# v's products last in a unit, three-term denominators in four blocks, mask awaited by key tile, in a pre-norm attention layer

**Trace summary.** How to read it: one execution, slowest core, us unless ns; L and a number is a source line. 1 busy time by engine, 2 the same in 40 slices (tenths; PEclk the granted TensorE clock), 3 DMA queues, 4 the chain that set the end, 5 groups by cost and what they waited for, 6 DMA issues and landing times.

```text
span 2083.6 us, 40441 instructions
## 1 busy us (share of the span) xinstructions
PE 1932.5 (93%) x14336; PEld 776.5 (37%) x14336; DVE 1557.3 (75%) x1587; ACT 1478.1 (71%) x1765; POOL 1302.1 (62%) x581
## 2 busy tenths in 40 slices
PE   3799899998999999999999999999899998999977
PEld 2334344343344333443334333334333343444312
DVE  5688777878768787687867877778767787767773
ACT  3577786677867788668876778767777677866672
POOL 0377567556666567656667557666557566676574
PEclk8999999999999999999999999999999999999999
DMA  5433244342444324343351434424234332442302
GB/s 177 122 87 96 82 112 132 88 107 64 120 112 124 83 76 132 86 122 86 92 142 56 115 93 117 119 74 119 81 109 122 88 106 66 117 122 64 74 1 81
DMA packets 103222, 206.61 MB, mean 99 GB/s; under 512 B 11616, under 2 KB 11744, under 8 KB 103008
## 3 DMA queue, kind: packets, MB, share of 16 engines
q1 hardware_dynamic: 103008, 203.80, 35.2%
HBM read 153.43 MB, written 50.33 MB: 98 GB/s over the span
## 4 chain that ended last, share of the span: by engine, by line
PE 76%; DVE 7%; issue 6%; DMA 5%; ACT 2%; POOL 1%; SPq 1%; DVEq 0%; ACTq 0%; POOLq 0%
PE ps L694 20%; PE ps L681 19%; PE ps L654 15%; PE ps L705 10%; PE ps L668 7%; PE ps L661 6%; DVE ring L905 4%; DMA k_stack<-k_parts 2%; DMA k_parts<-k_part 1%; SPq L513 1%; DMA edges<-adjT 1%; ACT hT_hi L776 1%; DVE k_part L918 1%; POOL acc L1079 1%; ACT ring L770 1%
## 5 line engine op out<-in xcount | busy, mean ns | idle before, releaser
L905 DVE TENSOR_TENSOR ring<-ps,mask 128x1024 f32<-128x1024 f32 x1024 | 1234.6, 1219 | 435.7 <-PE ps L681 399.9
L770 ACT ACTIVATE ring<-ring 128x1024 f32<-128x1024 f32 x1024 | 1069.7, 1051 | 382.9 <-DVE ring L905 374.6
L1079 POOL TENSOR_TENSOR acc<-ring 128x1024 f32<-128x1024 f32 x256 | 604.1, 2371 | 730.2 <-ACT ring L770 729.4
L681 PE MATMUL ps<-q_stack,k_stack 128*128 128x512 f16 x2048 | 610.4, 382 | 85.2 <-DVE ring L905 61.4
L1079 POOL TENSOR_TENSOR acc<-acc,ring 128x1024 f32<-128x1024 f32 x256 | 617.6, 2432 | 0.0
L694 PE MATMUL ps<-ring,v_sb 128*32 128x512 f32 x4096 | 509.1, 604 | 0.0
L681 PEld LDWEIGHTS ps<-q_stack,k_stack 128*128 128x128 f16 x2048 | 157.1, 98 | 481.8 <-DVE ring L905 246.4
L694 PEld LDWEIGHTS ps<-ring,v_sb 128*32 128x32 f32 x4096 | 100.9, 109 | 252.3 <-issue 218.1
L705 PE MATMUL ps<-acc,ones 128*32 128x512 f32 x1024 | 139.8, 597 | 2.7 <-issue 2.6
L705 PE MATMUL ps<-ring,ones 128*32 128x512 f32 x1024 | 137.3, 592 | 0.0
L661 PE MATMUL ps<-wv_hi,hT_hi 128*128 128x128 f16 x1024 | 103.1, 219 | 3.2 <-DVE k_part L918 3.2
(11 more groups left out here) (80 smaller groups left out, 1593.4 us busy)
## 6 DMA issues: line engine op xcount, KB each, us to landing
x_in<-x SPq DMA_DIRECT2D x168, 256.0 KB, 2.7
edges<-adjT SPq DMA_DIRECT2D x128, 256.0 KB, 2.9
q_stack<-q_parts SPq DMA_DIRECT2D x128, 256.0 KB, 4.9
k_stack<-k_parts SPq DMA_DIRECT2D x128, 256.0 KB, 5.0
q_parts<-q_part SPq DMA_DIRECT2D x32, 512.0 KB, 2.7
k_parts<-k_part SPq DMA_DIRECT2D x32, 512.0 KB, 2.9
out<-x_in SPq DMA_DIRECT2D x56, 256.0 KB, 2.1
ring<-x SPq DMA_DIRECT2D x2, 1024.0 KB, 6.6
```

The source lines that it names most:

```text
L681: i = nc.tensor.matmul(ps_s(j)[:, hh, :], stack["k"][:, up % 2, h, kt * P:(kt + 1) * P], stack["q"][:, up % 2, h, half * HALF:(half + 1) * ...
L770: nc.scalar.activation(tile, tile, ACT.Exp, scale=SCALE / UP / UP).then_inc(s["prob_ready"], 1)
L905: nc.vector.tensor_tensor(ring[:, slot_of(kt, pair), :].rearrange("p (a n) -> p a n", n=HALF), ps_s(j), mask[:, kt:kt + 1, half * HALF:(ha ...
L1079: nc.gpsimd.tensor_tensor(acc[:, group, pair, :], first_of, ring[:, slot_of(kt, pair), :], ALU.add).then_inc(s["sum_done"], 1)
```

**Old kernel.**

| what | before |
|---|---|
| median of 3 runs | 2085.54 us |
| lowest, highest | 2085.31, 2088.58 us |
| profiled execution, its time | 2085.51 us |
| its span in the profile | 2083.6 us |
| TensorE (PE) busy | 1932.5 us (93%) |
| VectorE (DVE) busy | 1557.3 us (75%) |
| ScalarE (ACT) busy | 1478.1 us (71%) |
| GpSimd (POOL) busy | 1302.1 us (62%) |
| granted TensorE clock, mean | 0.989 |

**Reference program.**

```python
h = jnp.maximum(_layernorm(x, axis=-1), 0.0)
q, k, v = (heads(h @ W + b) for W, b in ((Wq, bq), (Wk, bk), (Wv, bv)))
scores = jnp.einsum('bhqd,bhkd->bhqk', q, k) / math.sqrt(32)
scores = jnp.where(adj[:, None] == 0, -jnp.inf, scores)
attn = jax.nn.softmax(scores, axis=-1)
out = jnp.einsum('bhqk,bhkd->bhqd', attn, v)          # heads joined again
x = x + out @ Wo + bo
```

**Patch.** Seven things are changed. The denominators have three terms, A (key tiles 0 to 3), B (4 to 6) and 7, and GpSimd adds five key tiles to others in a sweep where it added four. The blocks go from five (steps 6, 10, 14, 16, 18 of a sweep) to four (6, 10, 14, 18). The free steps reach to step 31 of a unit where they ended at 28. The norms' products stand between the two halves of v and are spread with the others, where they had a step of their own; in unit 0 the first half of v comes behind all five y, in unit 1 y 7 before the second half of q. In unit 1 steps 4, 8, 12 and 16 are counted twice in the list of free steps. VectorE waits for the mask of one key tile at a time, and ScalarE makes the mask's tiles at later steps. The queue's waits for x's statistics, ahead of reloading x, stand at steps of their own (`RELOAD_AT`). VectorE's waits for ring buffers are written anew for the new sums.

```diff
--- before.py
+++ after.py
@@ -281,37 +281,41 @@
 PROJ = [("q", 0), ("q", 1), ("k", 0), ("k", 1), ("v", 0), ("v", 1)]
 NORMS = ("n", 0)
 PIECES = {"q": 12, "k": 12, "y": 12, "v": 48, "t": 4, "n": 16}
-COST = {"q": 216, "k": 216, "y": 216, "v": 58, "t": 125, "n": 60}
-
-
-
-BLOCKS = {6: ("p0", "p1"), 10: ("p2", "p3", "dA"), 14: ("p4", "p5"), 16: ("p6", "dB", "d6"), 18: ("p7", "d7")}
-TERMS = "AB67"
+COST = {"q": 216, "k": 216, "y": 216, "v": 58, "t": 125, "n": 25}
+
+
+
+BLOCKS = {6: ("p0", "p1"), 10: ("p2", "p3"), 14: ("p4", "p5", "dA"), 18: ("p6", "dB", "p7", "d7")}
+TERMS = "AB7"
+
+SUMMED = {1: 0, 2: 2, 3: 4, 5: 6, 6: 8}
+SUMS = 10
+SUMMED_AT = {"A": 6, "B": 10}
 BUSY = {r % SWEEP for r in BLOCKS}
-SLOTS = [j for j in range(1, 29) if j % SWEEP not in BUSY]
+SLOTS = [j for j in range(1, 32) if j % SWEEP not in BUSY]
 
 STATS_AT = {(1, 13): 0, (1, 17): 1, (1, 20): 2, (1, 23): 3, (1, 24): 4, (1, 25): 5, (1, 27): 6, (1, 29): 7}
+RELOAD_AT = {(1, 14): 0, (1, 18): 1, (1, 21): 2, (1, 24): 3, (2, 0): 4, (2, 1): 5, (2, 2): 6, (2, 3): 7}
 MEANS_AT, RSTD_AT, SHIFT_AT = (1, 31), (2, 1), (2, 3)
 NORMALISE_AT = {(2, 5): 0, (2, 7): 1, (2, 9): 2, (2, 11): 3, (2, 23): 4, (2, 25): 5, (2, 27): 6, (2, 29): 7}
 T_AT = {(2, 19): 0, (2, 21): 1, (2, 23): 2, (2, 25): 3, (2, 27): 4, (2, 29): 5, (3, 1): 6, (3, 3): 7}
-SLOTS_OF = [SLOTS, SLOTS, [j for j in SLOTS if j <= 17], [j for j in SLOTS if j >= 5]]
-NORMS_AT = [29, 29, 18, 29]
-MASK_AT = {3: [17, 18, 20, 22, 24, 26, 28, 30], 0: [1, 3, 5, 7, 8, 9, 11, 13]}
+SLOTS_OF = [SLOTS, sorted(SLOTS + [4, 8, 12, 16]), [j for j in SLOTS if j <= 17], [j for j in SLOTS if j >= 5]]
+MASK_AT = {3: [17, 19, 21, 23, 25, 27, 29, 30], 0: [3, 5, 8, 11, 13, 16, 19, 22]}
 EDGE_SLOTS = 2
 
 
 def chunk_list(up, first, last):
     ts = [] if last else [("t", t) for (u, _), t in T_AT.items() if u == up]
     if up == UNITS - 1:
-        return [] if last else ts + PROJ + [NORMS]
+        return [] if last else ts + PROJ[:5] + [NORMS, PROJ[5]]
     if up == 2:
-        return PROJ + [NORMS] + ts
+        return PROJ[:5] + [NORMS, PROJ[5]] + ts
     ys = [("y", t) for t in range(QT)]
     if up == 0 and not first:
-        return PROJ[:4] + ys[0:2] + [PROJ[4]] + ys[2:5] + [PROJ[5], NORMS]
+        return PROJ[:4] + ys[0:5] + [PROJ[4], NORMS, PROJ[5]]
     if up == 1 and not first:
-        return [ys[5], PROJ[0], ys[6], PROJ[1], ys[7]] + PROJ[2:] + [NORMS]
-    return PROJ + [NORMS]
+        return [ys[5], PROJ[0], ys[6], ys[7]] + PROJ[1:5] + [NORMS, PROJ[5]]
+    return PROJ[:5] + [NORMS, PROJ[5]]
 
 
 def spread_out(chunks, slots):
@@ -331,12 +335,12 @@
 
 def chunk_plan(up, first, last):
 
-    chunks = [c for c in chunk_list(up, first, last) if c != NORMS]
+    chunks = chunk_list(up, first, last)
     if not chunks:
         return {}
     plan = spread_out([c for c in chunks if c[0] != "t"], SLOTS_OF[up])
     plan.update({at: [("t", t, 0, PIECES["t"])] for (u, at), t in T_AT.items() if u == up and ("t", t) in chunks})
-    return {**plan, NORMS_AT[up]: [(*NORMS, 0, PIECES["n"])]}
+    return plan
 
 
 def chunk_ends(up, first, last):
@@ -579,8 +583,8 @@
                             continue
                         if up == 1 and first and j < X_SLOTS:
                             load_x(b + 1, j)
-                        if (up, j - 1) in STATS_AT:
-                            t = STATS_AT[up, j - 1]
+                        if (up, j) in RELOAD_AT:
+                            t = RELOAD_AT[up, j]
                             sp.wait_ge(s["x_stats"], (b + 1) * QT + t + 1)
                             load_x(b + 1, (t + X_SLOTS) % QT)
                         if (up, j - 1) in T_AT:
@@ -699,7 +703,7 @@
                 if term in "AB":
                     if term == "A" and not very_first:
                         pe.wait_ge(s["ln_done"], V)
-                    pe.wait_ge(s["sum_done"], 8 * V + 4 * (TERMS.index(term) + 1))
+                    pe.wait_ge(s["sum_done"], SUMS * V + SUMMED_AT[term])
                 for h in range(HG):
                     tile = acc[:, TERMS.index(term), h // 2, :] if term in "AB" else ring[:, slot_of(int(term), h // 2), :]
                     i = nc.tensor.matmul(ps[h * DH:(h + 1) * DH, BANK_D, :], ones[:], head_of(tile, h),
@@ -891,16 +895,14 @@
                 kt, pair = divmod(r, PAIRS)
                 V = U * SWEEPS + half
 
-                if kt < RING_KT:
-                    if not very_first:
-                        if kt < 2:
-                            dve.wait_ge(s["pv_done"], 8 * V + kt - 3)
-                            dve.wait_ge(s["sum_done"], 8 * V + 2 * kt - 3 + pair)
-                        else:
-                            dve.wait_ge(s["den_done"], len(TERMS) * V + kt - 3)
-                else:
-                    dve.wait_ge(s["pv_done"], 8 * V + kt - 3)
-                    dve.wait_ge(s["sum_done"], 8 * V + {4: 1, 5: 1, 6: 3, 7: 5}[kt] + pair)
+                before = (V - 1, kt + QT - RING_KT) if kt < RING_KT else (V, kt - RING_KT)
+                if not (kt < RING_KT and very_first):
+                    W, k = before
+                    dve.wait_ge(s["pv_done"], QT * W + k + 1)
+                    if k == QT - 1:
+                        dve.wait_ge(s["den_done"], len(TERMS) * (W + 1))
+                    else:
+                        dve.wait_ge(s["sum_done"], SUMS * W + SUMMED[k if k in SUMMED else k + 1] + pair + 1)
                 dve.wait_ge(s["score_ready"], U * TILES + j + 1)
                 nc.vector.tensor_tensor(ring[:, slot_of(kt, pair), :].rearrange("p (a n) -> p a n", n=HALF), ps_s(j),
                                         mask[:, kt:kt + 1, half * HALF:(half + 1) * HALF].to_broadcast([P, 2, HALF]), ALU.subtract)\
@@ -964,8 +966,8 @@
                 for up in range(UNITS):
                     U = unit_no(b, up)
                     for j in range(TILES):
-                        if up == 0 and j % SWEEP == 0:
-                            dve.wait_ge(s["mask_ready"], b * 2 * QT + QT * (j // SWEEP + 1))
+                        if up == 0 and j % PAIRS == 0:
+                            dve.wait_ge(s["mask_ready"], b * 2 * QT + j // PAIRS + 1)
                         masked(U, j, first and up == 0 and j < SWEEP)
                         if j == 4 and not (first and up == 0):
                             scale_o(U - 1, 1)
@@ -1069,13 +1071,14 @@
                 half, r = divmod(j, SWEEP)
                 kt, pair = divmod(r, PAIRS)
                 V = U * SWEEPS + half
-                group, k = divmod(kt, 3)
+                group, n = kt // 4, SUMS * V + SUMMED[kt] + pair
                 pool.wait_ge(s["prob_ready"], U * TILES + j + 1)
-                if k == 1 and pair == 0 and not very_first:
+                begins = kt % 4 == 1
+                if begins and pair == 0 and not very_first:
                     pool.wait_ge(s["den_done"], len(TERMS) * (V - 1) + group + 1)
-                if k == 2:
-                    pool.wait_ge(s["sum_done"], 8 * V + 4 * group + pair + 1)
-                first_of = ring[:, slot_of(kt - 1, pair), :] if k == 1 else acc[:, group, pair, :]
+                if not begins:
+                    pool.wait_ge(s["sum_done"], n - 1)
+                first_of = ring[:, slot_of(kt - 1, pair), :] if begins else acc[:, group, pair, :]
                 nc.gpsimd.tensor_tensor(acc[:, group, pair, :], first_of, ring[:, slot_of(kt, pair), :], ALU.add).then_inc(s["sum_done"], 1)
 
             def bias_x(b, first, g, t):
@@ -1097,7 +1100,7 @@
                             for t in range(QT):
                                 if bias_at[t] == up * TILES + j:
                                     bias_x(b, first, b - 1, t)
-                        if j % SWEEP // PAIRS in (1, 2, 4, 5):
+                        if j % SWEEP // PAIRS in SUMMED:
                             sums(U, j, first and up == 0 and j < SWEEP)
 
             pool.wait_ge(s["const_loaded"], 16 * 6)
```

**Estimate beforehand.** TensorE, busy 93% of the span, was taken to set the pace. Savings of 48 + 6 + 16 us less 10 us made 60 us, giving a forecast of 2025 us, between 1996 and 2050, faster with 0.92.

**After the run.** The kernel needs nearly the same time, 0.45% less.

The kernel after takes 2077.5 us (median of 5 runs, 2074.9 to 2079.4) against 2086.9 us before (median of 5 as well): 0.9955 of it, 95% interval 0.994 to 0.9969. It is faster, by 9 us where 60 were forecast, and outside the range.

A forecast was written before the change was run, and what follows sets the result against it.

The forecast's parts named there:

- the wait for k's stack: At a unit's start: filler now reaches the last step during the transfer, so 8 us of 13.6 us go.
- the wait for the mask: A wait of 15.5 us in the profile, forecast to shrink by 8 us, part being hidden or coming back.
- side effects: 10 us taken off for GpSimd's 128 more sums, v's second half reusing a bank, and step 18 holding back scores.
- the term: One of four denominator terms (eight matmuls, 0.86 us) leaves each of 64 sweeps: 55 us, of which 48 counted.
- the block that goes: At step 16 of a sweep: entering and leaving it costs some 0.1 us, 6 us saved in all.
- the later filler: At a unit's end: products up to the last step run during the transfer of k's stack, 8 us saved.
- the price of the bank: v's second half takes the first's bank with only the norms between; counted within 10 us off, no size of its own.
- The forecast's strongest way to the other side: GpSimd's sums and v's bank stall TensorE 1 us per sweep and unit, VectorE slows 4%: 2095 us; slower given 0.05.

**Why the prediction was wrong.**

**The main cause.** The change has two halves that work against each other. The three-term denominators in four blocks, made alone, take the kernel from 2091.0 to 2041.3 us, 49.7 us less. The rest, which is the new order of the other products with filler up to the last step and the new steps of unit 3's mask tiles, takes 40 to 46 us back: with order, last filler step, norms' step and these mask steps put back to those of before, and all else of the change kept, the kernel takes 2033.5 us, 0.9736 of before, where the whole change stands at 0.9955. The difference, 0.0219 of 2087 us, is 46 us; against the denominators alone, at 0.9763, it is 40.

TensorE in the profile of the kernel with order and mask steps put back:

```profile
PE 1866.3 (92%) x13824; PEld 768.3 (38%) x13824; DVE 1540.5 (76%) x1587; ACT 1470.1 (72%) x1765; POOL 1605.3 (79%) x709
```

Its span is 2034.4 us, 41 us less than the 2075.7 of the kernel after. TensorE is idle for 30 of these 41 us: 23.7 us is the wait of v's second half for the bank of the first, which is gone, 6.7 us the wait at the jump between graphs (16.0 against 9.3 us), and the other waits nearly cancel. The other 11.5 us are longer busy time for the same number of matmuls (1877.8 against 1866.3), at a mean granted clock of 0.986 against 0.991.

**The step that failed.** The forecast put all that the change does beside the denominators at 6 us won: 8 for the wait for k's stack, 8 for the wait for the mask, 10 off for side effects. The runs show 40 to 46 us lost. The parts do not simply add up. With the order put back and the new mask steps kept the kernel took 2063.8 us (0.9887); with these mask steps put back and two losses of the new order mended (v's second half a step later, unit 3's filler to step 28), 2065.4 us (0.99). Either of the two, the new mask steps or what is left of the new order, keeps most of the loss by itself.

**What was right: the term.** The forecast took 0.86 us per sweep from TensorE's chain and counted 48 of 55 us, and 6 more for the block that goes. Measured alone: 49.7 us of these 54. TensorE sets the pace, and VectorE, at 75%, is not close enough behind to take over, though TensorE's waits for it rise from 61.4 to 97.0 us in that kernel.

**What was wrong: the sign of the later filler.** The forecast said that filler up to the last step would hide the transfer of k's stack, and gave 8 us of a wait of 13.6 us for it. Of these 13.6 us, 9.5 come once, at the kernel's start, where there is no filler; only 4.1 us could go, and 2.6 went. Filler in the last steps of a graph also holds TensorE back at the jump to the next graph. In the trace that jump takes 4.2 to 4.3 us, and instructions behind it do not start before its end. It starts ahead of the end of the last matmuls, so part of it is hidden: 2.1 us where no filler stands in steps 29 to 31 (jump from 1021.8, last matmul until 1023.9), 1.3 us where v's products stand in step 31 (from 1041.1, until 1042.4). From the first masking of a graph to the second it is 3.8 to 4.2 us in the kernel after and 1.2 to 1.6 us where order and mask steps are put back. VectorE, the graph's end in the kernel after, then with order and mask steps put back (start us, length us):

```profile
1042.75 1.23 DVE L907 TENSOR_TENSOR ring<-ps,mask 128x1024 f32<-128x1024 f32 x1 [3.13 <-ACT mask L829]
1046.59 2.35 DVE L907 TENSOR_TENSOR ring<-ps,mask 128x1024 f32<-128x1024 f32 x2 [2.61 <-PE ps L685]
...
1292.35 1.23 DVE L907 TENSOR_TENSOR ring<-ps,mask 128x1024 f32<-128x1024 f32 x1 [3.22 <-ACT mask L829]
```

```profile
1024.89 1.22 DVE L908 TENSOR_TENSOR ring<-ps,mask 128x1024 f32<-128x1024 f32 x1 [2.53 <-PE ps L686]
1026.50 3.60 DVE L908 TENSOR_TENSOR ring<-ps,mask 128x1024 f32<-128x1024 f32 x3 [0.38 <-PE ps L686]
...
1267.78 5.09 DVE L908 TENSOR_TENSOR ring<-ps,mask 128x1024 f32<-128x1024 f32 x4 [2.75 <-issue]
```

One graph is 1292.35 - 1042.75 = 249.6 us long in the first and 1267.78 - 1024.89 = 242.9 us in the second. Of this difference 3.6 us (mean of five graphs) have come by the fourth masking, right behind the jump. With the filler of unit 3 alone ending at step 28 TensorE's wait at the jump fell from 16.0 to 4.4 us in all, and the kernel came to 0.991 of before, some 9 us better than the whole change.

The Trainium skill, on the page "Runtime: NRT & Kernel Launch", section "Instruction fetch mechanics", says that a taken branch to a target outside the fetched pages has to wait for their fetch. The trace agrees: 4312 ns where the branch is taken, 83 ns where it is not. That the time goes into a fetch is not shown by any run.

**What was wrong: the price of the bank.** The forecast saw that v's second half would use the bank of the first with only the norms between them, and put it with others into 10 us off. TensorE waits 23.7 us for that bank, 0.3 to 1.4 us in each of 30 units. A run in which the second half starts a step later halved the wait (11.6 us) and gained 12 us; made where unit 3's filler already ended at step 28, the same step took 12 us off the wait and gained 7.5 us (0.991 to 0.9874). Most of the wait is lost time. One of the longer waits in the kernel after (start us, length us):

```profile
1032.47 1.99 ACT L774 ACTIVATE ring<-ring 128x1024 f32<-128x1024 f32 x2
...
1033.08 0.22 PE L665 MATMUL ps<-wv_hi,hT_lo 128*128 128x128 f16 x1
...
1033.13 0.54 PE L668 MATMUL ps<-head,squares 128*128 128x4 bf16 x16
...
1034.36 0.58 ACT L790 ACTIVATE v_sb<-ps 128x512 f32<-128x512 f32 x1
...
1035.00 0.40 PE L665 MATMUL ps<-wv_hi,hT_hi 128*128 128x128 f16 x4 [1.32 <-ACT v_sb L790]
```

The first half is done at 1033.3, but ScalarE is in its exponentials, of 1.05 us each, until 1034.4 and empties the bank only then. The norms' products fill 0.5 us of that. So the mechanism was seen and its term was mis-sized.

**What was wrong: the mask's wait.** The forecast gave 8 us for a wait of 15.5 us that the profile put to the mask. With the mask awaited by key tile it was 15.0 us, although the tile awaited had been made in step 17 of the unit before: at the start of a graph VectorE is held by the way back of its own loop, 3.8 us from its branch to its next record in the kernel after and 2.8 us in the kernel before. The new steps of unit 3's mask tiles can even cost: with the old order the store of k went out 1.8 us behind its value, held in the queue by a wait for a mask tile, where it was 0.3 us with the mask steps of before; it then took 5.2 us in place of 3.8 in the graph looked at, for a reason that is not shown; and the kernel was 1.5% of before slower (0.9887 against 0.9736). In the new order, with the two losses mended, the same mask steps made no difference clear of noise (0.9874 with the new ones, 0.99 with those of before).

**The rivals.** The forecast's strongest way to the other side was half right: the bank of v did stall TensorE, 0.8 us a unit in the mean. GpSimd, 77% busy, held TensorE up for 5.3 us in all, 4.4 of them at the very end, where the last sweep has no filler. VectorE's masking did not slow beside it: 1219 ns before, 1218 after. The 2095 us of that rival do not follow from its terms: 1 us in each of 64 sweeps and 32 units and 4% of 1234 us are 145 us, where 2095 is 70 us above the forecast.

**What stays open.** Starting v's second half later, ending unit 3's filler at step 28 and putting its mask steps back, all in the kernel after, gave 2065.4 us, 0.99 of before, still far from 2033.5. Half of the bank's wait (14.1 us) is left in it, and a gap of 2.7 to 3.3 us between the first two maskings of a graph; what the rest of the new order costs by itself was not taken apart. The whole change with unit 3's mask steps alone put back was not run.

**What to carry to other kernels.**

Price the two halves of a change apart: a saving on the busiest engine is kept only as long as the new order puts no wait between its instructions. Before filler is moved to the end of a loop's body, look at the loop's jump: here the jump was hidden less when products stood behind the last scores. When a bank is used twice in a row, count the time of the copy that empties it, the queue of the copying engine included, and not only the work that stands between.

**What the runs showed of the hardware.**

The jump at the end of this loop takes 4.3 us on TensorE (3.4 in the kernel before, 4.0 with order and mask steps put back), against 0.08 us when it falls through; VectorE and ScalarE need 2.7 to 3.9 us for the same way in the kernel after. The Trainium skill, page "Advanced Engine Details and Errata", section "Control Flow Timing", has about 108 ns for a compare and branch; for the taken one the measurement differs, and decides.

Behind the longer stall the clock falls too. Two stretches around a graph's end, in the kernel after and with order and mask steps put back (stretch, its length, busy time and count of PE, PEld, DVE, ACT, POOL, then the granted clock, DMA share, GB/s):

```profile
1040.00:1046.00 6.00, 2.88 (x30) 1.32 (x23) 1.23 (x1) 4.38 (x6) 4.42 (x2) 0.95 0.33 97
1046.00:1052.00 6.00, 6.00 (x32) 1.95 (x34) 3.58 (x3) 2.50 (x3) 1.77 (x1) 0.76 0.01 3
```

```profile
1020.00:1026.00 6.00, 4.07 (x38) 1.08 (x36) 3.47 (x4) 4.09 (x6) 6.00 (x4) 1.00 0.46 123
1026.00:1032.00 6.00, 6.00 (x45) 2.01 (x43) 3.69 (x4) 3.40 (x4) 4.03 (x2) 1.00 0.15 48
```

Behind an idle time of 3.12 us part of the stretch runs at the lower of the two levels, 1.2 GHz (mean 0.76), and four matmuls take 1.85 us where they take 1.03 at 2.4 GHz; behind 1.93 us idle the clock stayed at 1.00 in this stretch. It is the same at all five jumps: the mean granted clock of 4 us behind the stall is 0.50 to 0.58 in the kernel after (idle 3.1 to 3.2 us), and 1.00 with order and mask steps put back (idle 1.6 to 2.0 us).

VectorE's last step of a unit's output, which reads two tiles in SBUF, got slower with the new order, the masking, which reads PSUM and SBUF, did not. The kernel after:

```profile
L962 DVE SCALAR_TENSOR_TENSOR oT_lo<-o_raw,b_up,oT_hi 128x1024 f16<-128x1024 f32 x32 | 75.7, 2365 | 1.2 <-ACT oT_hi L810 1.2
```

Its mean was 1816 ns before and 1846 with the denominators alone, and 2209 with the new order and GpSimd's sums of before, so the order counts and not the number of GpSimd's sums. In the trace of the kernel after such a step takes 1.3 us in 15 of 32 cases and 3.4 to 3.5 us in 15. The long ones have nearly a whole sum of GpSimd beside them (2.3 to 2.4 us), the short ones the last 0.3 us of one at most, before the next begins; with the denominators alone 7 of 32 are that long. No run here separates what this costs in time.
